# A decoder layer on one core: three of twelve context chunks weighed by products of halves

## The chip, the cores and the metric

The kernel runs on one core of a Trainium2 chip, as one launch. The time is the device time of that launch in microseconds. A core has TensorE (PE, matrix products into PSUM), VectorE (DVE), ScalarE (ACT), GpSimd (POOL) and SyncE (SP, which issues the transfers here). Each engine works through its own list of instructions in order, and the lists wait for each other by semaphores.

## The reference

One decoder layer in float32 over 32 sequences of 56 tokens with 128 features: a self-attention of Gaussian weights whose centres come from an LSTM, a cross-attention with 16 heads of 64 over a context of 1500 rows per sequence, and a feed-forward layer with four experts, each over a normalised input and added to it. The change touches the cross-attention alone:

```python
q = (Q @ WQ).reshape(N, ql, HEADS, DK)
k = (K @ WK).reshape(N, kl, HEADS, DK)
v = (V @ WV).reshape(N, kl, HEADS, DV)
compat = jnp.einsum('nqhk,nlhk->nhql', q, k) / math.sqrt(DK)
weights = jax.nn.softmax(compat, axis=3)
attn = jnp.einsum('nhqk,nkhv->nqhv', weights, v).reshape(N, ql, HEADS * DV)
return attn @ WO + bO
```

Here Q is the normalised token stream, and K and V are both the context.

## The kernel before, in words

A short first part does the self-attention and folds the weights: WQ with WK into one 128x128 matrix per head (`qk_w`) and WV with WO into another (`vo_w`), so that scores are products of the folded query with the raw context, and the weighted sum is taken of the raw context rows. Then come 32 batches, one per sequence, in 16 pairs; batch b = 2i + k is the k-th of pair i. Even batches have k = 0, odd ones k = 1. Pairs 0, 14 and 15 are written out, pairs 1 to 13 are a hardware loop (`sequence`, L286). The feed-forward layer ends the program.

The 1500 context rows of a batch are cut into 12 chunks of 125, and 16 heads times 56 tokens make 896 columns, in two halves of 448 (a PSUM bank each). The work on one batch is spread over two periods. In the period of batch b, TensorE weighs the 12 chunks of batch b and, between the weighings, makes the scores of batch b + 1. Step j of the period is: weigh chunk j, then scores of chunk j + 1, each half by half.

- Scores (`scores`, L689; the matmul is L699): query and context are split into a high part, rounded to the fp32r format, and a low remainder, and three fp32r products (high by high, high by low, low by high) are added in PSUM. ScalarE copies the scores into a ring of buffers (`keep_scores`, L977; the copy is L984), and VectorE keeps a running maximum (`run_maximum`, L1276; L1284).
- At the start of a period TensorE turns the maximum of the batch (`turn_max`, L703; L713), VectorE reduces it, and TensorE spreads it again (L721). VectorE subtracts it from each chunk (L1298), ScalarE takes the exponential in place (`exponential`, L986; L990). `SUBS_AT` and `EXPS_AT` say in which step each chunk is treated; the last two chunks come in step 5.
- GpSimd adds the chunks 0 to 11 one after the other into `prob_sum` (L443): eleven sums a batch, of 125x896 each. I number them by the chunk that they add, 1 to 11.
- Weighing (`weigh`, L724; the matmul is L733) is a plain f32 matmul of the context chunk with the exponentials; the profile shows each f32 matmul as two records. All 12 add up in two PSUM banks, and at the end of the period ScalarE and VectorE copy them out.

Into the steps from 6 on smaller pieces of TensorE are put by the table `PLACES` (L224), one word per step and one letter per place (after the first half of the weighing, after the second, after the first half of the scores, after the second): t turns a piece of the context of the batch after next, p projects weighted sums of the pair before, q makes queries for a later pair, s makes the totals of the exponentials for four heads by one-column products with a vector of ones (L580). Two PSUM banks are shared by these pieces in turn, and each waits until the piece before it in its bank has been read. ScalarE and VectorE have pieces of their own that answer to them: the high part of the turned context (L910), the queries (L968) and their split (ScalarE L975, VectorE L1273 in `query_lo`), reciprocals of the totals (L1310), and the scaled sum over heads (`add_heads`, L1312). The weighing waits with

```python
if half == 0 or j == 0:
    need(pe, "prob_done", step_count(b, j, half))
m = mm(usum_ps[:, half, :], ctx_nat[k][:, j, :], kept(k, j)[:, half, :], start=(j == 0), stop=(j == CH - 1))
```

The turn of the maximum waits for the last running maximum, and for the last reader of its bank.

## Time and profile before

| what | us |
|---|---|
| runs, median of 3 (lowest to highest) | 1574.97 (1573.03 to 1577.52) |
| profiled execution, its own time | 1572.63 |
| its span in the profile | 1570.9 |
| PE busy in the span | 1513.6 |
| DVE busy | 1124.2 |
| ACT busy | 904.8 |
| POOL busy | 792.8 |

The profile is of one execution. Its span goes from the first to the last instruction, and the launch's own time is 1.7 us more. PE is the engine that multiplies, PEld its loads of weights, which run beside the products. A matmul's busy time overlaps that of the next one, so what one costs is read from the distance between starts. Lines are those of the kernel before.

### The profile page before, as it was taken

The page shows a single profiled execution, that of the slowest core. Times are in us where ns is not written, and L with a number is a line of the kernel's source. Part 1 is how long each engine was busy: PE and PEld are TensorE (multiplying, and loading weights), DVE is VectorE, ACT ScalarE, POOL GpSimd, SP SyncE. Part 2 cuts the span into 40 slices and gives each one's busy share as a digit, 9 for nine tenths or more (in the row PEclk, how much of TensorE's full clock was granted, in tenths as well). Part 3 has the DMA queues.
Part 4 walks back from the last instruction along what each step waited for, and adds up shares of the span by engine and source line. Part 5 has one row for each costly group of instructions (what it writes and reads, how often), then busy time and mean ns, then how long its engine had stood idle before and what let it go on. Part 6 is the DMA issues. An engine that isn't in the chain of part 4 may idle for free.

```text
span 1570.9 us, 25257 instructions
## 1 busy us (share of the span) xinstructions
PE 1513.6 (96%) x7599; PEld 1091.9 (70%) x7599; DVE 1124.2 (72%) x1816; ACT 904.8 (58%) x1238; POOL 792.8 (50%) x407
## 2 busy tenths in 40 slices
PE   5897999999999999999999999999999999999897
PEld 3446767777777777777777777777777777777485
DVE  3338785868686868777786868686868686987756
ACT  4235675666666666666566666566666666665421
POOL 2002374555556565656555555555555556665611
PEclk9998998999999999999999999999999999999999
DMA  4100011100000000000001000100000000110000
GB/s 152 39 6 15 1 40 40 39 29 38 26 38 28 39 38 39 39 39 39 39 39 39 39 39 39 39 39 36 38 27 38 26 38 32 40 40 20 0 1 24
DMA packets 15251, 54.92 MB, mean 35 GB/s; under 512 B 1111, under 2 KB 6314, under 8 KB 15214
## 3 DMA queue, kind: packets, MB, share of 16 engines
q1 hardware_dynamic: 15214, 54.46, 9.2%
q8 instruction: 20, 0.33, 0.1%
q14 instruction: 17, 0.14, 0.0%
HBM read 53.54 MB, written 0.92 MB: 35 GB/s over the span
## 4 chain that ended last, share of the span: by engine, by line
PE 81%; DVE 9%; ACT 5%; issue 3%; POOL 1%; DMA 0%; DVEq 0%; POOLq 0%; ACTq 0%
PE ps L733 33%; PE ps L699 27%; PE ps L589 3%; PE ps L594 3%; PE ps L580 3%; DVE arena L1298 3%; PE ps L573 3%; PE ps L792 2%; ACT arena L990 2%; PE ps L713 2%; PE ps L511 1%; POOL arena L443 1%; ACT arena L890 1%; PE ps L721 1%; DVE arena L1284 1%
## 5 line engine op out<-in xcount | busy, mean ns | idle before, releaser
L1284 DVE TENSOR_TENSOR arena<-arena,ps 125x896 f32<-125x896 f32 x336 | 363.9, 1083 | 98.2 <-PE ps L699 98.0
L443 POOL TENSOR_TENSOR arena<-arena,ring 125x896 f32<-125x896 f32 x192 | 417.7, 2175 | 17.4
L699 PE MATMUL ps<-q_hi,ctxT_hi 128*125 128x448 f32 x768 | 400.5, 522 | 2.4 <-ACT arena L984 1.0
L443 POOL TENSOR_TENSOR arena<-arena 125x896 f32<-125x896 f32 x112 | 236.9, 2115 | 316.4 <-ACT arena L990 307.4
L733 PE MATMUL ps<-ring,ctx_nat 125*128 125x448 f32 x768 | 345.3, 546 | 0.0
L984 ACT ACTIVATE ring<-ps 125x896 f32<-125x896 f32 x192 | 176.3, 918 | 239.2 <-PE ps L733 148.9
L699 PE MATMUL ps<-q_hi,ctxT_lo 128*125 128x448 f32 x768 | 281.7, 367 | 0.0
L699 PE MATMUL ps<-q_lo,ctxT_hi 128*125 128x448 f32 x768 | 281.6, 367 | 0.0
L733 PE MATMUL ps<-arena,ctx_nat 125*128 125x448 f32 x576 | 242.9, 544 | 2.5
L1298 DVE TENSOR_TENSOR ring<-ring,ps 125x896 f32<-125x896 f32 x192 | 202.0, 1081 | 0.0
L699 PEld LDWEIGHTS ps<-q_hi,ctxT_hi 128*125 128x125 f32 x768 | 144.2, 188 | 64.2 <-issue 47.3
L699 PEld LDWEIGHTS ps<-q_lo,ctxT_hi 128*125 128x125 f32 x768 | 144.9, 189 | 60.1 <-issue 55.1
L990 ACT ACTIVATE ring<-ring 125x896 f32<-125x896 f32 x192 | 175.2, 945 | 1.5
L733 PEld LDWEIGHTS ps<-arena,ctx_nat 125*128 125x128 f32 x576 | 105.5, 189 | 84.9 <-issue 52.0
L984 ACT ACTIVATE arena<-ps 125x896 f32<-125x896 f32 x144 | 132.5, 920 | 49.1 <-PE ps L733 15.6
L733 PEld LDWEIGHTS ps<-ring,ctx_nat 125*128 125x128 f32 x768 | 135.5, 191 | 34.2 <-issue 28.3
L443 POOL TENSOR_TENSOR arena<-x_halves,arena 125x896 f32<-125x896 f32 x16 | 33.8, 2112 | 241.1 <-ACT arena L990 241.1
L1298 DVE TENSOR_TENSOR arena<-arena,ps 125x896 f32<-125x896 f32 (+1 forms) x160 | 150.1, 988 | 3.7 <-PE ps L721 3.7
L699 PEld LDWEIGHTS ps<-q_hi,ctxT_lo 128*125 128x125 f32 x768 | 142.8, 186 | 13.7
L990 ACT ACTIVATE arena<-arena 125x896 f32<-125x896 f32 (+1 forms) x160 | 139.1, 874 | 17.4 <-DVE arena L1298 14.0
L910 ACT ACTIVATE ctxT_hi<-ps 128x500 fp32r<-128x500 f32 x96 | 56.0, 583 | 105.4 <-PE ps L573 105.3
L1310 DVE RECIPROCAL sum_recip<-ps 112x4 f32<-112x4 f32 x64 | 11.7, 183 | 110.5 <-PE ps L580 110.5
(204 smaller groups left out, 1923.8 us busy)
## 6 DMA issues: line engine op xcount, KB each, us to landing
ctx_raw<-in_ctx_dram SPq DMA_DIRECT2D x32, 750.0 KB
ctx_nat<-in_ctx_dram SPq DMA_DIRECT2D x32, 750.0 KB
w_sb<-in_L_ffn_W_dram SPq DMA_DIRECT2D x1, 1024.0 KB
resid<-in_x_dram SPq DMA_DIRECT2D x1, 896.0 KB, 6.5
out_dram<-ctx_raw SPq DMA_DIRECT2D x4, 224.0 KB, 2.5
ctx_raw<-in_L_xattn_WQ_dram SPq DMA_DIRECT2D x1, 512.0 KB
w_sb<-in_L_xattn_WK_dram SPq DMA_DIRECT2D x1, 512.0 KB
w_sb<-in_L_xattn_WV_dram SPq DMA_DIRECT2D x1, 512.0 KB
```

The lines of the kernel that those rows point to most:

```text
L443: g.tensor_tensor(summed, chunk[0] if j == 1 else summed, chunk[j], ALU.add).then_inc(s["prob_added"], 1)
L573: m = tr(ps[:, bank, c * CR:(c + 1) * CR], ctx_in[k][:, which * TG + c, :], ident[0:CR, 0:CR])
L580: m = mm(ps[0:TOK, bank, n:n + 1], prob_sum[:, 4 * which + n].rearrange("p b q -> p (b q)"), ones[0:CR, 0:1], start=True, stop=True)
L589: m = mm(ps[0:TOK, bank, n * D:(n + 1) * D], u_sum[:, h].rearrange("p b q -> p (b q)"), vo_w[:, h, :], start=True, stop=True)
L594: m = mm(ps[:, bank, n * TOK:(n + 1) * TOK], qk_w[:, 4 * which + n, :], xT[:, bass.ds(pair, 1), :].rearrange("p k t -> p (k t)"), start=Tr ...
L699: m = mm(score_ps[j % 2][:, half, :], cx[k][:, rows], q[k][:, cols], start=(n == 0), stop=(n == 2))
L733: m = mm(usum_ps[:, half, :], ctx_nat[k][:, j, :], kept(k, j)[:, half, :], start=(j == 0), stop=(j == CH - 1))
L910: a(ctxT_hi[k][:, which * MC:(which + 1) * MC], ps[:, bank, 0:MC], ACT.Copy).then_inc(s["ctxT_hi_done"], 1)
L984: a(kept(k, j), score_ps[j % 2], ACT.Copy).then_inc(s["copied"], 1)
L990: a(kept(k, j)[:, part], kept(k, j)[:, part], ACT.Exp, scale=SCALE).then_inc(s["prob_done"], 1)
L1284: v.tensor_tensor(run_max, kept(k, 0) if j == 1 else run_max, score_ps[j % 2], ALU.max).then_inc(s["maxed"], 1)
L1298: v.tensor_tensor(kept(k, j)[:, part], kept(k, j)[:, part], ps[0:CR, SIDE + part.start:SIDE + part.stop, 0:HALF], ALU.subtract).then_inc(s ...
```

## The change

In chunks 7, 9 and 11 of the batches of pairs 0 to 13, weighing is done as the scores are, by fp32r products of halves: context high by exponential high, context low by exponential high, context high by exponential low. Each half of 448 columns takes three products, so a chunk has six in place of two f32 matmuls. The high half of the exponentials is a copy by ScalarE (`high_probability`), the low half a subtraction by GpSimd (`low_probability`), both into one buffer that the next split chunk reuses, so that the copy waits until the split chunk before has been weighed. The halves of the three context chunks are made by GpSimd once a batch (`context_halves`), behind the last weighing of the batch before. On TensorE both high products of both halves go first, and the two with `p_lo` last, behind a wait.

Two pieces of VectorE in even batches move: the query's low half from step 9 to step 10, and the last addition of `add_heads` (now `finish_heads`) to the end of the period. In odd batches the four totals (s) move from steps 9 and 10 to steps 10 and 11. Memory for the new buffers comes from `xnorm`, which loses its own space: it lies in the late ring for the first two uses, and for the third in two groups that take turns. `rows_b` moves into the arena.

```diff
+    SPLIT = (7, 9, 11)
+    NS = len(SPLIT)
...
-        xnorm = sb("xnorm", [TOK, PAIRS, D])
+        p_hi, p_lo = [sb(name, [CR, 2, HALF], F32R) for name in ("p_hi", "p_lo")]
+        ctx_hi, ctx_lo = [sb(name, [CR, NS, D], F32R) for name in ("ctx_hi", "ctx_lo")]
...
-                  ".... .... .... .... .... .... t... t.q. t.q. q.qs sss. ....")
+                  ".... .... .... .... .... .... t... t.q. t.q. q.q. .sss s...")
...
+        LOW_AFTER = {7: 7, 9: 9, 11: 11}
...
+        def split_chunks(i, k):
+
+            return () if isinstance(i, int) and i >= PAIRS - 2 else SPLIT
+
+        def split_count(b, j):
+
+            return NS * b + SPLIT.index(j) + 1
+
+        def halves_free(b, j):
+
+            n = SPLIT.index(j)
+            return CH * b + (SPLIT[n - 1] + 1 if n else 0)
...
+            def context_halves(i, k):
+
+                nb = 2 * i + k
+                chunks = slice(SPLIT[0], SPLIT[-1] + 1, SPLIT[1] - SPLIT[0])
+                need(pool, f"nat_in{k}", 16 * (i + 1))
+                need(pool, "weighted", CH * nb)
+                g.tensor_tensor(ctx_hi[:], ctx_nat[k][:, chunks, :], ones[0:CR, None, :].to_broadcast((CR, NS, D)), ALU.mult).then_inc(s["ctx_hi_done"], 1)
+                need(pool, "ctx_hi_done", nb + 1)
+                g.tensor_tensor(ctx_lo[:], ctx_nat[k][:, chunks, :], ctx_hi[:].bitcast(F32), ALU.subtract).then_inc(s["ctx_lo_done"], 1)
+
+            def low_probability(b, k, j):
+
+                need(pool, "prob_hi_done", split_count(b, j))
+                g.tensor_tensor(p_lo[:], kept(k, j), p_hi[:].bitcast(F32), ALU.subtract).then_inc(s["prob_lo_done"], 1)
...
+                    if j in LOW_AFTER and LOW_AFTER[j] in split_chunks(i, k):
+                        low_probability(b, k, LOW_AFTER[j])
...
+                if split_chunks(i, k):
+                    context_halves(i + k, 1 - k)
...
+                if j in split_chunks(i, k):
+                    n = SPLIT.index(j)
+                    if half == 0:
+                        if n == 0:
+                            need(pe, "ctx_lo_done", b + 1)
+                        need(pe, "prob_hi_done", split_count(b, j))
+                    for cx in (ctx_hi, ctx_lo):
+                        mm(usum_ps[:, half, :], cx[:, n, :], p_hi[:, half, :], start=False, stop=False)
+                    if half == 1:
+                        need(pe, "prob_lo_done", split_count(b, j))
+                        for part in range(2):
+                            m = mm(usum_ps[:, part, :], ctx_hi[:, n, :], p_lo[:, part, :], start=False, stop=(j == CH - 1))
...
+            def high_probability(b, k, j):
+
+                need(act, "prob_done", step_count(b, j))
+                need(act, "weighted", halves_free(b, j))
+                a(p_hi[:], kept(k, j), ACT.Copy).then_inc(s["prob_hi_done"], 1)
...
                 for j in range(CH):
+                    if j > SPLIT[0] and j + 1 in split_chunks(i, k):
+                        high_probability(b, k, j + 1)
                     if j:
                         side_copies(i, k, j - 1, (1, 2, 3))
                     side_copies(i, k, j, (0,))
                     if j and not last:
                         keep_scores(b + 1, 1 - k, j)
+                    if j == SPLIT[0] - 2 and split_chunks(i, k):
+                        high_probability(b, k, SPLIT[0])
...
+                if count == 3:
+                    need(dve, "xT_ps", 2 * GROUPS + q - 1 if q > 1 else 0)
...
-                if which == 3:
-                    need(dve, "head_added", H * (pair + 1))
-                    v.tensor_tensor(tile, tile, odd_heads[:], ALU.add).then_inc(s["x2_done"], 1)
+
+            def finish_heads(pair):
...
-                    if j == (6 if k else 9) and not last_pair:
+                    if j == (6 if k else 10) and not last_pair:
                         query_lo(i + 1, k)
...
+                if k == 0 and not (isinstance(i, int) and i == 0):
+                    finish_heads(i - 1)
```

How the lists change is seen at three places. First GpSimd in the odd batch of pair 0 from sum 5 on (`wo_raw` is chunk 5, `ring6` to `ring11` are chunks 6 to 11); the loop has the same order with register arithmetic between. Before:

```order
L443 TENSOR_TENSOR arena<-arena,wo_raw 125x16x56
L443 TENSOR_TENSOR arena<-arena,ring6 125x16x56
L443 TENSOR_TENSOR arena<-arena,ring7 125x16x56
L443 TENSOR_TENSOR arena<-arena,ring8 125x16x56
L443 TENSOR_TENSOR arena<-arena,ring9 125x16x56
L443 TENSOR_TENSOR arena<-arena,ring10 125x16x56
L443 TENSOR_TENSOR arena<-arena,ring11 125x16x56
L448 TENSOR_TENSOR resid<-resid,bO_b 112x1024
```

After (`late_ring` holds chunks 6 to 11):

```order
L485 TENSOR_TENSOR arena<-arena,wo_raw 125x16x56
L485 TENSOR_TENSOR arena<-arena,late_ring 125x16x56 x2
L470 TENSOR_TENSOR p_lo<-late_ring,p_hi 125x896
L485 TENSOR_TENSOR arena<-arena,late_ring 125x16x56 x2
L470 TENSOR_TENSOR p_lo<-late_ring,p_hi 125x896
L485 TENSOR_TENSOR arena<-arena,late_ring 125x16x56 x2
L470 TENSOR_TENSOR p_lo<-late_ring,p_hi 125x896
L492 TENSOR_TENSOR resid<-resid,bO_b 112x1024
L463 TENSOR_TENSOR ctx_hi<-ctx_nat0,ones 125x384
L465 TENSOR_TENSOR ctx_lo<-ctx_nat0,ctx_hi 125x384
```

Behind sums 7, 9 and 11 stands now a subtraction for `p_lo`, and the batch ends with two pieces for the next batch's context halves.

Second TensorE at the end of the same odd batch, from the first totals on (`ones,arena`), with weighings (`ring,ctx_nat`) and scores (`q_hi` and `q_lo`). Before:

```order
L580 MATMUL ps<-ones,arena 112x1 x4
L733 MATMUL ps<-ring,ctx_nat 128x448
L580 MATMUL ps<-ones,arena 112x1 x4
L733 MATMUL ps<-ring,ctx_nat 128x448
L580 MATMUL ps<-ones,arena 112x1 x4
L699 MATMUL ps<-q_hi,ctxT_hi 125x448
L699 MATMUL ps<-q_lo,ctxT_hi 125x448
L699 MATMUL ps<-q_hi,ctxT_lo 125x448
L580 MATMUL ps<-ones,arena 112x1 x4
L699 MATMUL ps<-q_hi,ctxT_hi 125x448
L699 MATMUL ps<-q_lo,ctxT_hi 125x448
L699 MATMUL ps<-q_hi,ctxT_lo 125x448
```

After, from the first totals on, which stand right behind weighing 10 (products of `p_hi` belong to weighing 11):

```order
L627 MATMUL ps<-ones,arena 112x1 x4
L746 MATMUL ps<-q_hi,ctxT_hi 125x448
L746 MATMUL ps<-q_lo,ctxT_hi 125x448
L746 MATMUL ps<-q_hi,ctxT_lo 125x448
L627 MATMUL ps<-ones,arena 112x1 x4
L746 MATMUL ps<-q_hi,ctxT_hi 125x448
L746 MATMUL ps<-q_lo,ctxT_hi 125x448
L746 MATMUL ps<-q_hi,ctxT_lo 125x448
L627 MATMUL ps<-ones,arena 112x1 x4
L785 MATMUL ps<-p_hi,ctx_hi 128x448
L785 MATMUL ps<-p_hi,ctx_lo 128x448
L627 MATMUL ps<-ones,arena 112x1 x4
```

The first totals stood ahead of weighing 10 and stand behind it now, and the last have moved into the split weighing 11, which goes on behind them with two high products and the two of `p_lo`.

Third VectorE in an even batch of the loop, from the query's low half in step 9 on in the list before (L1273; L1328 and L1330 are additions of heads, L1334 the last addition):

```order
L1273 TENSOR_TENSOR q_lo<-arena,q_hi 128x896
L216 REGISTER_ALU x2
L1330 SCALAR_TENSOR_TENSOR resid<-ps,sum_recip,resid 112x128
L216 REGISTER_ALU
L1328 SCALAR_TENSOR_TENSOR odd_heads<-ps,sum_recip,odd_heads 112x128
L216 REGISTER_ALU
L1330 SCALAR_TENSOR_TENSOR resid<-ps,sum_recip,resid 112x128
L216 REGISTER_ALU
L1328 SCALAR_TENSOR_TENSOR odd_heads<-ps,sum_recip,odd_heads 112x128
L216 REGISTER_ALU
L1334 TENSOR_TENSOR resid<-resid,odd_heads 112x128
L216 REGISTER_ALU x2
```

After, from the last addition of a head on (L1358 is the running maximum, L1347 the query's low half, L1411 the last addition, L1364 the reduction that opens the next period):

```order
L1402 SCALAR_TENSOR_TENSOR odd_heads<-ps,sum_recip,odd_heads 112x128
L223 REGISTER_ALU x2
L1358 TENSOR_TENSOR arena<-arena,ps 125x896
L223 REGISTER_ALU
L1347 TENSOR_TENSOR q_lo<-arena,q_hi 128x896
L223 REGISTER_ALU x2
L1358 TENSOR_TENSOR arena<-arena,ps 125x896
L223 REGISTER_ALU
L1411 TENSOR_TENSOR resid<-resid,odd_heads 112x128
L223 REGISTER_ALU
L1364 TENSOR_REDUCE max_all<-ps 112x4
```

The query's low half stood ahead of the additions of step 9 and stands behind the running maximum of step 10 now; the last addition stood ahead of that maximum and stands behind the one of step 11.

## Rows read from the trace of the kernel before

**Rows 1.** Page, part 1: busy time, share of the span and instructions of each engine.
```profile
PE 1513.6 (96%) x7599; PEld 1091.9 (70%) x7599; DVE 1124.2 (72%) x1816; ACT 904.8 (58%) x1238; POOL 792.8 (50%) x407
```

**Rows 2.** Windows (even, odd batch): stretch, its us; busy us of PE, PEld, DVE, ACT, POOL; PEclk.
```profile
756.54:796.21 39.67, 39.59 (x181) 28.48 (x181) 32.90 (x48) 24.79 (x30) 23.20 (x11) 1.00 0.10 39
796.21:839.16 42.95, 42.87 (x213) 31.75 (x213) 29.12 (x35) 27.13 (x34) 24.08 (x11) 1.00 0.09 36
```

**Rows 3.** Timeline of PE, one chunk: start, busy time (us), engine, line, operation, count.
```profile
805.00 1.67 PE L733 MATMUL ps<-arena,ctx_nat 125*128 125x448 f32 x4
806.16 0.72 PE L699 MATMUL ps<-q_hi,ctxT_hi 128*125 128x448 f32 x1
806.72 0.36 PE L699 MATMUL ps<-q_lo,ctxT_hi 128*125 128x448 f32 x1
...
807.74 1.67 PE L733 MATMUL ps<-arena,ctx_nat 125*128 125x448 f32 x4
```

**Rows 4.** Timeline of PE, odd batch: both halves of weighing 7, first half of weighing 9.
```profile
819.10 0.92 PE L733 MATMUL ps<-ring,ctx_nat 125*128 125x448 f32 x2
...
820.28 0.92 PE L733 MATMUL ps<-ring,ctx_nat 125*128 125x448 f32 x2
...
827.20 0.92 PE L733 MATMUL ps<-ring,ctx_nat 125*128 125x448 f32 x2
```

**Rows 5.** Groups by form: busy us, mean ns (or x count: ns min/median/max, first, last start).
```profile
L975 ACT ACTIVATE q_hi<-arena 128x896 fp32r<-128x896 f32 x32 | 30.1, 940 | 0.0
L1273 DVE TENSOR_TENSOR q_lo<-arena,q_hi 128x896 fp32r<-128x896 f32 x32 | 35.9, 1121 | 1.1 <-ACT q_hi L975 1.1
L443 POOL TENSOR_TENSOR arena<-arena,ring x192: 2076/2105/3018, 192.9 to 1489.0; 125x896 f32<-125x896 f32 x192
L733 PEld LDWEIGHTS ps<-ring,ctx_nat 125*128 125x128 f32 x768 | 135.5, 191 | 34.2 <-issue 28.3
```

**Rows 6.** Timelines: GpSimd sum 8 and VectorE in an odd batch; sums 6, 7, even batch.
```profile
817.56 2.97 POOL L443 TENSOR_TENSOR arena<-arena,ring 125x896 f32<-125x896 f32 x1
817.49 1.08 DVE L1273 TENSOR_TENSOR q_lo<-arena,q_hi 128x896 fp32r<-128x896 f32 x1
773.55 4.30 POOL L443 TENSOR_TENSOR arena<-arena,ring 125x896 f32<-125x896 f32 x2
```

**Rows 7.** Timelines, even batch: weighing of chunks 7 and 9 (PE), scores kept (ACT).
```profile
780.33 0.92 PE L733 MATMUL ps<-ring,ctx_nat 125*128 125x448 f32 x2
788.38 1.67 PE L733 MATMUL ps<-ring,ctx_nat 125*128 125x448 f32 x4
790.37 0.92 ACT L984 ACTIVATE ring<-ps 125x896 f32<-125x896 f32 x1 [2.04 <-DVE arena L1284]
```

**Rows 8.** Timelines, end of an even batch: last scores, turn of the maximum; last maximum.
```profile
794.50 0.36 PE L699 MATMUL ps<-q_hi,ctxT_lo 128*125 128x448 f32 x1
796.21 0.42 PE L713 MATMUL ps<-ident,arena 125*112 125x125 f32 x2
794.99 1.09 DVE L1284 TENSOR_TENSOR arena<-arena,ps 125x896 f32<-125x896 f32 x1 [0.87 <-PE ps L699]
```

**Rows 9.** Windows and one PE row: clock of TensorE (PEclk) around the sums of chunk totals.
```profile
249.90 1.00 PE L580 MATMUL ps<-ones,arena 125*112 125x1 f32 x8 [0.95 <-ACT arena L968]
250.66:260.90 10.24, 10.24 (x32) 7.32 (x33) 1.64 (x4) 0.92 (x1) 0.00 (x0) 0.50 0.00 0
830.93:834.34 3.41, 3.41 (x25) 2.87 (x25) 1.45 (x3) 0.55 (x1) 0.00 (x0) 1.00 0.00 0
1493.11:1496.53 3.42, 3.42 (x11) 3.03 (x10) 0.04 (x1) 0.00 (x0) 0.00 (x0) 0.50 0.02 5
```

**Rows 10.** Timelines, first batch: last six sums on GpSimd, weighing of chunks 9, 11.
```profile
192.95 13.36 POOL L443 TENSOR_TENSOR arena<-arena,ring 125x896 f32<-125x896 f32 x6
204.81 0.54 PE L733 MATMUL ps<-ring,ctx_nat 125*128 125x448 f32 x1
210.25 0.92 PE L733 MATMUL ps<-ring,ctx_nat 125*128 125x448 f32 x2
```

More of the change, by code:

```diff
@@ L120, in decoder_layer @@
         ring.append(wo_raw[0:CR].rearrange("p f n -> p (f n)")[:, 0:HQ].rearrange("p (a b) -> p a b", a=2))
-        ring += [sb(f"ring{n}", [CR, 2, HALF])[:] for n in range(len(ring), CH)]
+        late_ring = sb("late_ring", [128, (CH - len(ring)) * HQ])
+        ring += [late_ring[0:CR, n * HQ:(n + 1) * HQ].rearrange("p (a b) -> p a b", a=2) for n in range(CH - len(ring))]
+        xnorm_first = late_ring[0:TOK, 0:PAIRS * D].rearrange("p (k d) -> p k d", k=PAIRS)
         first_odd = x_halves[0:CR].bitcast(F32).rearrange("p (a b) -> p a b", a=2)
@@ L730, in weigh @@
                         need(pe, f"nat_in{k}", 16 * (i + 1))
-                if half == 0 or j == 0:
-                    need(pe, "prob_done", step_count(b, j, half))
-                m = mm(usum_ps[:, half, :], ctx_nat[k][:, j, :], kept(k, j)[:, half, :], start=(j == 0), stop=(j == CH - 1))
+                if j in split_chunks(i, k):
[10 more added lines that the diff above has]
+                            m = mm(usum_ps[:, part, :], ctx_hi[:, n, :], p_lo[:, part, :], start=False, stop=(j == CH - 1))
+                else:
+                    if j == half == 0 and isinstance(i, int) and i == PAIRS - 2 and k == 0:
+                        need(pe, "ctx_lo_done", b + 1)
+                    if half == 0 or j == 0:
+                        need(pe, "prob_done", step_count(b, j, half))
+                    m = mm(usum_ps[:, half, :], ctx_nat[k][:, j, :], kept(k, j)[:, half, :], start=(j == 0), stop=(j == CH - 1))
                 if half == 1:
@@ L1079, in period @@
                         a(b1_r[0:E, 0, :], b1_sb[:], ACT.Copy).then_inc(s["b1_hi_done"], 1)
-                assert not slot_work(i, k, CH - 1) or last
+                assert last or all(what == "sums" for what, _, _ in slot_work(i, k, CH - 1))
             sequence(act, period)
@@ L1331, in add_heads @@
                     m.then_inc(s["head_added"], 1)
-                if which == 3:
-                    need(dve, "head_added", H * (pair + 1))
-                    v.tensor_tensor(tile, tile, odd_heads[:], ALU.add).then_inc(s["x2_done"], 1)
+            def finish_heads(pair):
+                tile = resid[:, bass.ds(pair * D, D)]
+                need(dve, "head_added", H * (pair + 1))
+                v.tensor_tensor(tile, tile, odd_heads[:], ALU.add).then_inc(s["x2_done"], 1)
             route_count = [0]
@@ L1521, in _ @@
             add_heads(PAIRS - 1, 3, Y_BANK)
+            finish_heads(PAIRS - 1)
             need(dve, "x2_done", PAIRS)
```

19 lines of the change are left out of this document (12 added, 7 removed).

## Prediction

> **What bounds the kernel now.** I read the busy shares first, then one even and one odd batch by windows, then the timeline of each engine there, and last the waits. TensorE is busy for 96% of the span and GpSimd for 50% [rows 1]. In the middle of the run TensorE is busy for all but 0.08 us of an even batch and of an odd one, at full clock, while VectorE works 32.9 of 39.7 us, ScalarE 24.8 and GpSimd 23.2 [rows 2]. So a microsecond taken from TensorE's stream is a microsecond off the batch, as long as nothing that TensorE waits for comes later. The reader should look at three things: the price of a product at TensorE, the moment when each new half is ready, and who already arrives just in time.
>
> **What a chunk's weighing costs.** From one weighing to the next are 2.74 us [rows 3]: a weighing of two f32 matmuls (four records) and six score products of fp32r, each 448 columns. The last five score products and the way to the next weighing take 807.74 - 806.72 = 1.02 us, 0.204 us each; six take 1.22, which leaves 1.52 us for the f32 weighing. The change replaces it, in 84 of the 384 chunks (3 chunks, 28 batches), by six fp32r products of the same 448 columns: 1.22 us. Each such chunk saves 0.29 us, all of them 24.5 us, if no product waits. The trace has no fp32r product with ctx_hi as weights; the loads of weights of ctx_nat, 128 columns wide, take 191 ns [rows 5] and hide behind 204 ns, so I price it like a score product. The Trainium skill ("TensorE: Matmul & The Clock Gate", Back-to-back issue gap) gives a matmul alone N / 2.4 + 2.5 ns, which as an estimate is 189 ns here, 1.14 us a chunk and 32 us in all. The rows have 204 ns for 448 columns, so the measurement decides.
>
> **The new work on the other engines.** ScalarE gets three copies of 896 columns a batch at 0.94 us, by the one fp32r copy of that size [rows 5]: 2.8 us, 27.6 of 39 us. Two of them sit in front of pieces that TensorE could wait for. The first delays exponentials 10 and 11, the copy of the turned context and the copy of score chunk 6 by 0.94 us; scores 8, which need that copy, stand behind the whole of weighing 7. GpSimd gets three subtractions of 896 columns at 2.11 us, the median of its sums of that size, whose longest is 3.02 [rows 5], and two pieces of 384 columns, by proportion 0.9 us each (an estimate from 2.11): 23.2 + 8.1 = 31.3 us of a batch. The last two run between the end of a batch's weighing and the first sum of the next, in the 16 us that GpSimd is idle in a batch [rows 2]. VectorE gets nothing; two pieces move. No DMA is added; the waits on ctx_lo are met four chunks early.
>
> **Odd batches, chunk 7.** The low half stands on GpSimd behind sum 7, where sum 8 stood. Sum 8 started at 817.56 and took 2.97 us instead of 2.11, because VectorE subtracted the query (two inputs in SBUF) from 817.49 to 818.57 [rows 6]; that piece is not moved in odd batches. So the low half is ready at 820.53, and with 0.13 us from one engine's end to TensorE's start (796.08 to 796.21 in [rows 8]) TensorE can go on at 820.66. It gets there earlier: weighing 7 starts at 819.10, and the second half of it at 820.28 [rows 4]; less 0.76 us for one f32 half, the turn between them takes 0.42. Four high products and the turn end at 819.10 + 0.82 + 0.42 = 820.34. It waits 0.32 us, so this chunk costs 0.03 us more than before. Behind this wait stand the next scores and everything of the batch.
>
> **Odd batches, chunks 9 and 11.** Sums 8, 9 and the low half of 9 follow at 2.19 us each (2.11 and a gap of 0.08) and end at 827.1; TensorE reaches weighing 9 at 827.2 [rows 4] and wants that half after four products and a query piece, past 828. The half of 11 is the sixth piece behind that of 7 and is ready at 833.7; the batch ended at 839.16 [rows 2], and its last two products start near 838. Both chunks save 0.29. The odd batch gains 0.58 - 0.03 = 0.55 us.
>
> **Even batches.** Sum 7 ends at 777.85 [rows 6], its low half at 780.04; TensorE wants it at 780.33 + 0.82 + 0.42 = 781.57 [rows 7], 1.4 us later. The half of 9 is ready at 786.6 and wanted at 788.38 - 0.29 + 0.82 = 788.9 [rows 7]. Both chunks save 0.29. Chunk 11 is different. The batch ends with the turn of the maximum, which needs VectorE's last maximum, which needs the last score product: started at 794.50, maximum 794.99 to 796.08, turn at 796.21 [rows 8], 1.71 us in all. TensorE's own way is 0.20 + 1.52 = 1.72: a dead heat, and no wait stands in the profile. With the weighing at 1.22 TensorE arrives 0.28 us early and waits for VectorE. So chunk 11 gains nothing in an even batch. Its low half can come late for free: ScalarE's copy for chunk 9's place (790.37, 0.92 us, 0.29 earlier now) [rows 7] is followed by the high half until 791.9, the low half until 794.1, or 795.0 if the moved query piece overlaps it, and the last products would end at 795.5; the turn cannot start before 796.21 - 0.58 = 795.63. The even batch gains 0.58 us.
>
> **Pair 0.** Its even batch has no projections, so TensorE runs ahead of GpSimd. The six sums end at 206.31, 2.25 us apart [rows 10]. In the new order the low half of 9 is the eleventh piece and takes that place: ready at 206.44, wanted at 204.81 - 0.29 + 0.82 = 205.34, a wait of 1.1 us. That of 11 comes three pieces later, 213.2, and is wanted at 210.25 - 0.58 + 1.1 + 0.82 = 211.6: 1.6 us, or 2.5 with the query piece beside it. Less 0.87 saved that is 1.8 to 2.7 us lost; I take 2. Its odd batch now has a wait of 0.95 us for ScalarE between one-column sums, and then the clock is 0.50 for 10.24 us [rows 9], which costs half of that, 5.1. With the sums moved the wait falls behind a full weighing and is nearer 0.75. Ends: nothing or 5.5 us gained. I take 4, nearer the upper end, because the stretch ahead of the wait holds more columns than now.
>
> **The sum.** 13 pairs times (0.58 + 0.55) are 14.7 us; pair 0 gives 4 - 2 = 2; pairs 14 and 15 are not split, and their moved normalisation waits for a turn that ended earlier. Together 16.7 us. The profiled execution took 1572.6 us (span 1570.9), which becomes 1555.9; the median of the three runs stands 2.3 above it, so the forecast is **1558 us**. A measurement of this kernel can tell about 0.3%, 4.7 us, from no change.
>
> **Rivals.**
> 1. *Everything hides.* If GpSimd's subtraction is not slowed and VectorE's maximum starts earlier, all 24.5 us come, and pair 0 gives up to 5.5 less 2: 1547 to 1551. Against it stand sum 8's 2.97 us and the dead heat. Chance 0.13.
> 2. *The clock falls in odd batches.* This is the one that ends slower. The four one-column sums now stand from behind weighing 10 into weighing 11, with 1.63 us of other products between the first and the last instead of 2.1, and the profile has a fall after such sums and a wait. Against: in an odd batch before, the clock stayed at 1.00 through them [rows 9]. The shortest low stretch in the profile is 3.42 us at 0.50 [rows 9], 1.7 us lost; ten of these, or four of 10.24, eat the 16.7 us. A fall in each of 13 batches gives at least 1558 + 22 = 1580: chance 0.06. One to six short falls give 1560 to 1568: chance 0.13.
> 3. *GpSimd writes fp32r slower than f32.* No row has it. Nearest rows: VectorE and ScalarE take the same for both (1.08 and 0.94 us), so below 2.11 us there is nothing to expect; above, I take the contended 3.0 us for each and 0.9 more where the query overlaps. Then the odd chunk 7 waits 0.9 us more and the even chunk 11 0.7 us more: 1.6 us a pair against 1.13, 6 us lost in 13 pairs, about 1577. From 0.7 us a piece on, the gain is gone. Chance 0.12.
> 4. *The products are no cheaper.* A pitch of 0.25 us in place of 0.204 would give 1575. For it: these weights and ones with p_lo have not run. Against: fp32r score products, copies of the same shape. Chance 0.06.
>
> **The numbers.** The forecast has 0.50. Faster by over 0.3%: the forecast, rival 1, the few falls, and a little of rival 3, 0.78. Within 0.3%: most of rival 3 and of rival 4, 0.14. Slower: 0.08. The range from 1550 to 1571 holds the forecast with its bounds, the few falls and part of rivals 1 and 3.
>
> **What would show it.** Right: six products in 1.22 us where weighing 7, 9 and 11 stood; in odd batches an idle TensorE of about 0.3 us ahead of the p_lo products of chunk 7, released by GpSimd, with a subtraction of about 3 us there; in even batches about 0.3 us ahead of the turn of the maximum, released by VectorE; batches of 39.1 and 42.4 us. Wrong: PEclk below 1.00 near the sums of odd batches; p_lo subtractions well over 2.2 us elsewhere; waits ahead of chunk 9.

## The result, and the profile after

The change made the kernel slightly slower: 1579.88 us median of 20 runs against 1572.36 of 20 runs of the kernel before beside them, a ratio of 1.0045 (95% interval 1.0035 to 1.0055). The forecast was 1558, from a median of three runs; over 20 the kernel before is 2.6 us lower (1572.36 against 1574.97), so the same gain would read 1555.7 here. The profiled execution after took 1580.54 us (span 1578.8, before 1570.9); below, "before" is the execution of [rows 1 to 10].

The page's part 1 after, to be read beside [rows 1]:

```profile
PE 1512.3 (96%) x7767; PEld 1141.7 (72%) x7767; DVE 1162.3 (74%) x1816; ACT 969.0 (61%) x1322; POOL 1024.3 (65%) x549
```

TensorE issues 168 more products than before and is busy no longer, while the span is longer by 7.9 us. Where these came from is read from the starts of the batches' turns of the maximum (L713 before, L760 after):

| stretch | before, us | after, us | change |
|---|---|---|---|
| start to the first turn of the maximum | 175.70 | 179.18 | +3.48 |
| pair 0, even and odd batch | 84.96 | 85.58 | +0.62 |
| pairs 1 to 13 (26 batches) | 1074.30 | 1077.52 | +3.22 |
| pairs 14 and 15 without the last batch (not split) | 125.34 | 124.29 | -1.05 |
| last batch and tail | 110.6 | 112.2 | +1.6 |

The forecast had -14.7 where the table has +3.22, and that is where it failed. The windows view shows why. Its columns are those of [rows 2]: stretch, its us, busy us of PE, PEld, DVE, ACT, POOL, then PEclk, the granted clock of TensorE (1.00 is 2.4 GHz, 0.50 is 1.2 GHz); the last two, DMA share and GB/s, are not used here. First an even and an odd batch of pair 5, then the odd batch of pair 7 and the even one behind it:

```profile
598.03:637.58 39.55, 38.91 (x187) 29.53 (x186) 33.30 (x48) 27.19 (x33) 31.94 (x17) 1.00 0.10 39
637.58:679.65 42.07, 41.99 (x219) 32.94 (x219) 31.47 (x36) 29.25 (x37) 31.79 (x16) 1.00 0.09 37
802.41:846.43 44.02, 43.94 (x218) 34.62 (x219) 31.51 (x36) 29.27 (x37) 31.74 (x16) 0.95 0.09 35
846.43:887.28 40.85, 40.22 (x187) 30.79 (x186) 33.39 (x48) 27.18 (x33) 31.91 (x17) 0.97 0.10 38
```

At full clock the odd batch takes 42.07 us instead of 42.95, more gain than forecast (0.88 against 0.55), and the even one 39.55 instead of 39.67, less (0.12 against 0.58). The sum, 1.00 a pair and 13.0 in 13 pairs, is near the forecast's 14.7, by luck: one batch gains too much and the other too little. But in pair 7 the clock stood below 1.00, and both batches are longer than before. The same view over the low stretches (PEclk 0.50) that begin in the loop of pairs 1 to 13:

```profile
347.41:350.82 3.41, 3.41 (x15) 3.12 (x15) 0.94 (x3) 1.35 (x2) 1.36 (x2) 0.50 0.09 13
429.33:436.16 6.83, 6.83 (x28) 6.33 (x28) 2.84 (x6) 1.35 (x2) 2.00 (x2) 0.50 0.07 16
760.42:763.84 3.42, 3.42 (x15) 3.13 (x15) 0.98 (x3) 1.35 (x2) 1.47 (x2) 0.50 0.08 16
842.34:849.17 6.83, 6.83 (x28) 6.33 (x28) 2.88 (x6) 1.35 (x2) 2.00 (x2) 0.50 0.08 15
1091.52:1094.93 3.41, 3.41 (x15) 3.12 (x15) 0.84 (x3) 1.13 (x2) 1.06 (x2) 0.50 0.06 11
1255.36:1262.18 6.82, 6.82 (x28) 6.28 (x28) 3.00 (x6) 1.35 (x2) 2.00 (x2) 0.50 0.08 21
```

There were none before between 260.90 and 1493.11. These are 30.7 us at 1.2 GHz instead of 2.4; with 4.1 us of a fall that pair 0 hands on to batch 2, some 35 us, of which the batches lose about half, 16 us: 3.22 + 13.0. TensorE's timeline (start, busy time, engine, line, operation) shows what stood there when the clock fell at 842.34:

```profile
838.89 0.85 PE L627 MATMUL ps<-ones,arena 125*112 125x1 f32 x8
...
840.30 0.86 PE L627 MATMUL ps<-ones,arena 125*112 125x1 f32 x8
...
841.72 0.94 PE L627 MATMUL ps<-ones,arena 125*112 125x1 f32 x8
842.52 0.72 PE L785 MATMUL ps<-p_hi,ctx_hi 125*128 125x448 f32 x1
843.04 0.57 PE L785 MATMUL ps<-p_hi,ctx_lo 125*128 125x448 f32 x1
843.42 1.51 PE L627 MATMUL ps<-ones,arena 125*112 125x1 f32 x8
```

The engine is not idle ahead of the fall: no row has an idle time in front. It works through the moved totals, the third of which starts 2.83 us after the first, and from the first product of weighing 11 to the second are 0.52 us (842.52 to 843.04), where the same two rows are 0.29 apart in pair 5 (677.56 to 677.85). All six stretches lie like this one: they begin behind or among the totals of an odd batch, and reach into the next even one.

### The profile page after: what moved, and what is told of

It is laid out like the page before. It is cut to its first block, busy times and chain, and to the rows that moved or that the text cites. A ratio compares the mean times of both kernels' runs of the same rounds, so it can differ in the third digit from the quotient of the medians.

```text
span 1578.8 us, 26064 instructions
## 1 busy us (share of the span) xinstructions
PE 1512.3 (96%) x7767; PEld 1141.7 (72%) x7767; DVE 1162.3 (74%) x1816; ACT 969.0 (61%) x1322; POOL 1024.3 (65%) x549
## 4 chain that ended last, share of the span: by engine, by line
PE 75%; DVE 12%; ACT 4%; POOL 4%; issue 4%; DVEq 1%; DMA 0%; POOLq 0%; ACTq 0%
PE ps L746 25%; PE ps L795 22%; PE ps L785 4%; PE ps L636 4%; POOL arena L485 3%; PE ps L641 3%; PE ps L627 3%; DVE arena L1372 3%; PE ps L854 2%; PE ps L620 2%; PE ps L760 2%; DVE arena L1358 2%; PE ps L789 2%; ACT arena L1052 2%; PE ps L558 1%
## 5 line engine op out<-in xcount | busy, mean ns | idle before, releaser
L1358 DVE TENSOR_TENSOR arena<-arena,ps 125x896 f32<-125x896 f32 x336 | 363.4, 1082 | 104.5 <-PE ps L746 104.4
L485 POOL TENSOR_TENSOR arena<-arena,late_ring 125x896 f32<-125x896 f32 x192 | 418.1, 2178 | 12.7
L746 PE MATMUL ps<-q_hi,ctxT_hi 128*125 128x448 f32 x768 | 383.6, 499 | 2.1 <-ACT xT L933 0.6
L1046 ACT ACTIVATE late_ring<-ps 125x896 f32<-125x896 f32 x192 | 176.3, 918 | 244.0 <-DVE arena L1358 112.7
L1372 DVE TENSOR_TENSOR late_ring<-late_ring,ps 125x896 f32<-125x896 f32 x192 | 202.0, 1081 | 0.0
L470 POOL TENSOR_TENSOR p_lo<-late_ring,p_hi 125x896 fp32r<-125x896 f32 x84 | 178.7, 2128 | 23.2 <-ACT p_hi L1058 21.1
L795 PE MATMUL ps<-late_ring,ctx_nat 125*128 125x448 f32 x432 | 191.0, 540 | 0.0
L1052 ACT ACTIVATE late_ring<-late_ring 125x896 f32<-125x896 f32 x192 | 175.2, 945 | 1.5
L463 POOL TENSOR_TENSOR ctx_hi<-ctx_nat,ones 125x384 fp32r<-125x384 f32 x29 | 29.0, 999 | 101.8 <-PE ps L789 101.8
L795 PEld LDWEIGHTS ps<-late_ring,ctx_nat 125*128 125x128 f32 x432 | 76.4, 190 | 20.9 <-issue 17.2
```

Of the source, the lines that this page charges most:

```text
L470: g.tensor_tensor(p_lo[:], kept(k, j), p_hi[:].bitcast(F32), ALU.subtract).then_inc(s["prob_lo_done"], 1)
L485: g.tensor_tensor(summed, chunk[0] if j == 1 else summed, chunk[j], ALU.add).then_inc(s["prob_added"], 1)
L746: m = mm(score_ps[j % 2][:, half, :], cx[k][:, rows], q[k][:, cols], start=(n == 0), stop=(n == 2))
L1046: a(kept(k, j), score_ps[j % 2], ACT.Copy).then_inc(s["copied"], 1)
L1052: a(kept(k, j)[:, part], kept(k, j)[:, part], ACT.Exp, scale=SCALE).then_inc(s["prob_done"], 1)
L1358: v.tensor_tensor(run_max, kept(k, 0) if j == 1 else run_max, score_ps[j % 2], ALU.max).then_inc(s["maxed"], 1)
```

## The experiments

Each kernel was timed beside the kernel before on the same chip; ratios are to that, with 95% intervals. The loop's time is the stretch of pairs 1 to 13 (26 batches) in the run's own profile, to be held against 1074.30 before and 1077.52 after.

| kernel | ratio (interval) | loop, us | even, odd batch at full clock |
|---|---|---|---|
| the change | 1.0045 (1.0035 to 1.0055) | 1077.5 | 39.55, 42.07 |
| totals back | 0.9982 (0.9968 to 0.9997) | 1065.7 | 39.57, 42.41 |
| totals alone | 1.0004 (0.9990 to 1.0017) | 1082.4 | 39.65, 42.93 |
| query back | 1.0047 (1.0026 to 1.0067) | 1077.5 | 39.10, 42.1 |
| totals spread | 0.9986 (0.9969 to 1.0003) | 1066.1 | 39.59, 42.40 |
| both back | 0.9929 (0.9906 to 0.9953) | 1059.7 | 39.15, 42.37 |
| totals late, query back | 0.9897 (0.9877 to 0.9918) | 1056.7 | 39.08, 42.07 |
| both back, early halves | 0.9909 (0.9887 to 0.9931) | 1059.5 | 39.11, 42.37 |
| products issued again | 0.9967 (0.9952 to 0.9981) | 1067.7 | 39.52, 42.49 |
| two chunks | 0.9870 (0.9849 to 0.9891) | 1059.1 | 39.11, 42.35 |
| from pair 1 | 0.9838 (0.9815 to 0.9861) | 1055.2 | 39.08, 42.07 |
| chunks 5, 7, 9 | 1.0189 (1.0163 to 1.0215) | 1103.5 | 40.28, 44.50 |
| totals late, early halves | 0.9891 (0.9868 to 0.9914) | 1056.7 | 39.1, 42.1 |

Loop and batches are of one profiled execution of each kernel. The mean granted clock is there for every run: 0.973 to 0.981 in the 20 of the change, 0.969 to 0.978 in the nine of "query back", and 0.983 to 0.994 in each run of the other kernels and of the kernel before beside them. So the lower clock of the change and of "query back" is not that of one execution each; where it falls, the profiles alone show.

Theory A was that the totals' new place lets the clock fall; theory B that waits in even batches, behind the moved query piece, eat the gain; theory C that the memory that changed places slows the start.

### Totals back

```diff
-                  ".... .... .... .... .... .... t... t.q. t.q. q.q. .sss s...")
+                  ".... .... .... .... .... .... t... t.q. t.q. q.qs sss. ....")
```

> The changed kernel with one edit: in odd batches the four one-column totals go back to the places that they had before the change (the first behind chunk 9, the last before weighing 11). Theory A (the clock falls because the totals moved in among shorter weighings): the six falls behind the totals of odd batches are gone, about 30 us at 0.50, so 15 us come back; the first total may wait up to 0.3 us for GpSimd's sum 11, 4 us in all: 1564 to 1570, ratio to before 0.995 to 0.998. Theory B (waits in even batches and at GpSimd eat the gain): 1578 to 1582, the falls matter little. Theory C (the prologue's moved memory): 1578 to 1582 too, with the loop's batches as fast as before the edit.

Measured: 0.9982, just above theory A's range and far from the other two. All six falls in the loop are gone; the loop went from 1077.5 to 1065.7 us. So the place of the totals decides, in one edit. What was expected of the odd batch was right in size and wrong in reason. It takes 42.41 us instead of 42.07, but no total waited for GpSimd: sum 11 ended and the first total started 0.12 us later. The time is at the batch's end, by TensorE's timeline:

```profile
675.41 0.37 PE L746 MATMUL ps<-q_hi,ctxT_lo 128*125 128x448 f32 x1
...
676.44 0.57 PE L789 MATMUL ps<-p_lo,ctx_hi 125*128 125x448 f32 x2
677.14 1.06 PE L760 MATMUL ps<-ident,arena 125*112 125x125 f32 x8
```

From the last score product to the turn of the maximum are 1.73 us, VectorE's last maximum and the ways to and from it, as in even batches [rows 8]; the two p_lo products need only 0.41 of the 0.70 us ahead of the turn. So with the totals ahead of the last scores, chunk 11 gains nothing in an odd batch either. In the change's place one set of totals, 0.72 us, stands inside weighing 11 and fills that wait: the move bought 0.34 us a batch and paid for it with the clock.

### Totals alone

```diff
-                  ".... .... .... .... .... .... t... t.q. t.q. q.qs sss. ....")
+                  ".... .... .... .... .... .... t... t.q. t.q. q.q. .sss s...")
```

(In the kernel before; nothing is split. The edit also loosens an assertion, which gives no instruction.)

> The kernel before with one edit: the four totals of odd batches stand where the change puts them; nothing is split. Theory A in its simple form (the place of the totals makes the falls): falls at 0.50 behind the totals in 4 to 8 of 14 odd batches, 1.7 to 5 us lost in each, 1578 to 1595. Theory A in its narrow form (only the totals among shortened weighings fall): no new fall, 1571 to 1574, ratio 0.999 to 1.001. Theory B: 1571 to 1574.

Measured: 1.0004, between the two forms of the theory. The profile has three new falls behind totals, fewer than the four to eight expected; in its windows view:

```profile
499.98:506.81 6.83, 6.83 (x25) 5.04 (x25) 2.09 (x4) 1.35 (x2) 0.00 (x0) 0.50 0.05 8
916.41:923.23 6.82, 6.82 (x24) 4.99 (x24) 2.25 (x5) 1.35 (x2) 0.00 (x0) 0.50 0.05 9
1332.83:1339.66 6.83, 6.83 (x23) 4.96 (x24) 2.69 (x5) 1.35 (x2) 0.00 (x0) 0.50 0.05 12
```

They cost the loop 8.1 us (1082.4). Pair 0 gave 6 us back: its odd batch took 42.92 us instead of 48.90, without the fall of 10.24 us that [rows 9] show. So in this execution the place alone, without the split, is enough for falls; with the shorter weighings there are twice as many (one profiled execution of each). The granted clock of its 12 runs, 0.987 to 0.993, is not below that of the kernel before beside them, 0.985 to 0.994: pair 0 lost a fall while the loop got some, and this run is the weakest of the evidence for the totals. What the move did to pair 0 is what the prediction hoped for.

### Query back

```diff
-                    if j == (6 if k else 10) and not last_pair:
+                    if j == (6 if k else 9) and not last_pair:
```

> The changed kernel with one edit: in even batches VectorE's query_lo is issued at step 9 again and not at step 10. Theory B (the even batches' waits eat the gain): the idle 0.56 us of TensorE before the turn of the maximum goes to 0.1 or less, 14 times 0.45 us, 1572 to 1575. Theory A: the falls stay, about 15 us; at best the 6 us of the waits come back, 1574 to 1580, and if the piece meets a low half at step 9 instead, 1579 to 1582.

Measured: 1.0047, no change against the kernel after, yet the mechanism of theory B is there. In the change VectorE's query piece (L1347) at step 10 starts while GpSimd subtracts the low half of chunk 11, takes 1.82 us, and the last maximum (L1358) starts behind it. Timelines of GpSimd, VectorE and TensorE in the kernel after:

```profile
633.40 2.10 POOL L470 TENSOR_TENSOR p_lo<-late_ring,p_hi 125x896 fp32r<-125x896 f32 x1 [1.25 <-ACT p_hi L1058]
634.63 1.82 DVE L1347 TENSOR_TENSOR q_lo<-arena,q_hi 128x896 fp32r<-128x896 f32 x1
636.37 1.07 DVE L1358 TENSOR_TENSOR arena<-arena,ps 125x896 f32<-125x896 f32 x1
...
637.58 1.06 PE L760 MATMUL ps<-ident,arena 125*112 125x125 f32 x8 [0.56 <-DVE arena L1358]
```

The waits view of the kernel after and of this one, columns: for whom, us in total, times, longest:

```profile
PE ps L760 <- DVE arena L1358: 8.8, 14, 1.4
```

```profile
PE ps L760 <- DVE arena L1358: 0.8, 1, 0.8
```

Even batches fell to 39.10 us, 0.45 less, 5.9 us in 13. But the clock took it back: ten low stretches in the loop instead of six, 47.8 us instead of 30.7. Two of them:

```profile
670.58:677.40 6.82, 6.82 (x27) 6.23 (x27) 3.33 (x6) 1.35 (x2) 2.00 (x2) 0.50 0.10 25
1005.08:1011.91 6.83, 6.83 (x27) 6.26 (x27) 3.26 (x6) 1.35 (x2) 2.01 (x2) 0.50 0.11 32
```

As long as the totals stand where they do, a wait taken away elsewhere gains nothing here.

### Totals spread

```diff
-                  ".... .... .... .... .... .... t... t.q. t.q. q.q. .sss s...")
+                  ".... .... .... .... .... .... t... t.q. t.q. q.qs .s.s .s..")
```

> The changed kernel with one edit: in odd batches the four totals stand apart, one behind chunk 9's last score half, two in chunk 10 with one score half or weighing half between, one behind the first half of weighing 11 as far as places allow (places 9.3, 10.1, 10.3, 11.1). Theory A: with at least one full half between any two the falls are fewer than six, or none: 1564 to 1572. If the falls come from the shorter weighings of 9 and 11 whatever the totals do: 1575 to 1582. Theory B: 1578 to 1582.

Measured: 0.9986, inside theory A's range and the same as with the totals back, and no fall in the loop. The odd batch takes 42.40 us. One fall behind totals is left, from 1411.47 to 1414.88 in the odd batch of pair 14, which is not split: its last totals start at 1410.87. So standing apart makes falls rarer and does not rule them out.

### Both back

The edits of "totals back" and "query back" together.

> The changed kernel with its two moves undone: the totals in their places of before, query_lo of even batches at step 9; the split of the three chunks stays. If the place of the totals makes the falls and the place of query_lo the wait before the turn of the maximum (theory A, refined by the first four runs), the two add up: odd batches 42.41 us (as with the totals alone put back), even batches 39.11 (as with query_lo alone put back), no fall in the loop, 14.7 us of 13 pairs, less some 2 to 4 in the prologue: 1560 to 1565, ratio 0.991 to 0.995. If a fall comes from the shorter even batch instead (rival: less work, lower clock), 1568 to 1580.

Measured: 0.9929, the two add up as expected: 39.15 and 42.37 us, no fall in the loop behind pair 0's, 1059.7 us. In the loop 1074.3 - 1059.7 = 14.6 us are gained, the number of the prediction (14.7) by other terms: in the odd batch chunk 7 gains its 0.29 us, where a loss of 0.03 was forecast, and chunk 11 gains nothing, where 0.29 was.

### Totals late, query back

```diff
-                  ".... .... .... .... .... .... t... t.q. t.q. q.q. .sss s...")
+                  ".... .... .... .... .... .... t... t.q. t.q. q.q. ss.s s...")
-                    if j == (6 if k else 10) and not last_pair:
+                    if j == (6 if k else 9) and not last_pair:
```

> As the run before, but the totals start one place after sum 11 is ready for sure and keep two halves of other products inside: the first in the middle of chunk 10, one half weighing to the second, two score halves to the third, two products to the fourth. Theory A, distance decides: no falls, and no wait for GpSimd, so odd batches 42.08 and even ones 39.11: 1556 to 1561, ratio 0.989 to 0.992. If falls come back in some batches with this order: 1562 to 1575.

Measured: 0.9897, 1557.95 us. The last set of totals stays inside weighing 11, the others begin earlier with both score halves between the second and the third. Windows of an even and an odd batch:

```profile
588.98:628.06 39.08, 38.88 (x188) 29.53 (x186) 33.31 (x48) 27.19 (x33) 31.53 (x17) 1.00 0.10 39
628.06:670.13 42.07, 41.99 (x218) 32.98 (x219) 30.82 (x36) 29.30 (x37) 32.20 (x16) 1.00 0.09 37
```

Against "query back" this is one edit, one letter of the table moved by two places. There ten low stretches began in the loop; here none does, the end of pair 0's fall apart, and the odd batch keeps its 42.07 us. The granted clock of every run says it too: 0.969 to 0.978 there, 0.987 to 0.989 here.

### Early halves

The kernel "both back" with one more edit: `context_halves(0, 0)` on GpSimd moved from behind the powers of layer norm 2 to ahead of those of the decay weights (`wsum`).

> As the first run of this set, with the first two context pieces of GpSimd (both halves for batch 0, 0.99 us each) issued before the decay weights' powers and not behind layer norm 2. Theory of the prologue: these two pieces stretched two or three of VectorE's 0.34 us normalisations to 1.03 to 1.15 us, 2.2 us late, and moved the first score stage; the first turn of the maximum then comes near 176.5 and not 178.9, 2.2 us less than the first run of this set, if they do not hold a step of the recurrence instead (up to 1 us each). Rival: the prologue differs by the clock alone; no change.

Measured: 0.9909 against 0.9929, intervals that overlap; the profile decides. In the kernel after, VectorE normalises for the last two groups in 4.35 us, by GpSimd's two first pieces beside it (timelines of both):

```profile
148.21 4.35 DVE L1204 TENSOR_SCALAR late_ring<-resid,meanvar,rstd 112x128 f32<-112x128 f32 x8
149.39 0.98 POOL L463 TENSOR_TENSOR ctx_hi<-ctx_nat,ones 125x384 fp32r<-125x384 f32 x1
150.45 0.99 POOL L465 TENSOR_TENSOR ctx_lo<-ctx_nat,ctx_hi 125x384 fp32r<-125x384 f32 x1
```

With the pieces early, at 25.43 and 26.51 us where GpSimd is idle for 105 us behind them, the same eight instructions take 2.36 us, as they did before the change:

```profile
148.78 2.36 DVE L1204 TENSOR_SCALAR late_ring<-resid,meanvar,rstd 112x128 f32<-112x128 f32 x8
151.05 1.08 DVE L1347 TENSOR_TENSOR q_lo<-arena,q_hi 128x896 fp32r<-128x896 f32 x1
```

The first turn of the maximum came at 175.28 us instead of 178.45. Two of the 3.2 us are these pieces; with the rest goes a low stretch of the start (151.54 to 158.36), which is gone too, and no run takes the two apart.

### Products issued again

```diff
+                for _ in range(again):
+                    mm(score_ps[j % 2][:, half, :], ctxT_hi[k][:, rows], q_hi[k][:, cols], start=True, stop=True)
...
-                            scores(b + 1, 1 - k, j + 1, half)
+                            scores(b + 1, 1 - k, j + 1, half, int(k == 1 and j == CH - 2))
```

> The changed kernel, with work added and nothing moved: in odd batches the first score product of each half of chunk 11 is issued twice (the second start writes the same result), two products of 448 columns more between the totals, 0.41 us a batch by 0.204 each, 6 us in all. Theory A: the falls behind the totals stop, 15 us come back against 6: 1569 to 1573, faster with more work. Rival (the falls come from something else, a wait or the sums themselves): 1584 to 1588.

Measured: 0.9967, faster than the change by 0.8% with more work in it. The odd batch grew by the two products, to 42.49 us:

```profile
633.26:675.75 42.49, 42.41 (x220) 33.34 (x221) 31.45 (x36) 29.27 (x37) 31.79 (x16) 1.00 0.09 36
```

Of the falls behind totals one is left (1331.41 to 1334.82); the loop is 9.8 us shorter than the change's. Nothing was moved and no wait was taken away (VectorE's 14 waits at the turn still sum to 8.8 us), so it is neither the totals' order nor a wait as such, but what TensorE does among them. The two products also make each odd batch 0.42 us longer and so shift every later one; that this one execution was spared the falls by luck is unlikely, since all 12 runs have a granted clock of 0.987 to 0.991. The Trainium skill ("TensorE: Matmul & The Clock Gate", Part 1: The HAM clock gate) says that the clock follows how busy the engine has lately been; this run agrees with the direction: one fall instead of six with 0.41 us more work a batch. "Query back", with a wait less and more falls, does not fit it so simply, and the busy time of the profile doesn't show it: the low stretches are busy to the last hundredth.

### Two chunks, from pair 1, and chunks 5, 7, 9

All three start from "totals late, query back". Two chunks:

```diff
-    SPLIT = (7, 9, 11)
+    SPLIT = (7, 9)
```

(`LOW_AFTER` goes with it, here and in the run with chunks 5, 7 and 9.)

> As the kernel with the totals from the middle of chunk 10 on and query_lo at step 9 (ratio 0.990), with chunks 7 and 9 alone split and chunk 11 weighed in f32. If chunk 11 gains nothing in an even batch because the turn of the maximum waits for VectorE's last maximum: even batches stay at 39.1 us, odd ones go from 42.08 to 42.37, 4 us lost in all, ratio 0.992 to 0.993. If it gains there too: even batches 39.4 us, 8 us lost, ratio 0.995.

Measured: even batches 39.11 us, so chunk 11 gains nothing there, as predicted; odd ones 42.35. The total was better than expected (0.987, not 0.992): pair 0 took 36.10 and 43.40 us instead of 37.71 and 45.64, since its low half of chunk 11 came too late and a fall stood in its odd batch.

From pair 1:

```diff
-            return () if isinstance(i, int) and i >= PAIRS - 2 else SPLIT
+            return () if isinstance(i, int) and (i == 0 or i >= PAIRS - 2) else SPLIT
...
-            context_halves(0, 0)
```

(with the counts of the semaphores lowered by pair 0's).

> As the kernel with the totals from the middle of chunk 10 on and query_lo at step 9, with pair 0 not split: the first context halves are made at the end of batch 1, so nothing of theirs stands beside layer norm 2 either. Theory: batch 0 back at 36.06 us (from 37.71), the first turn of the maximum at 175.5 to 176.5 (from 179.4), batch 1 loses at most 0.87; 4 us less, 1552 to 1556, ratio 0.986 to 0.989. Rival (the prologue and pair 0 are ruled by where the clock falls): no change within 2 us, ratio 0.989 to 0.991.

Measured: 0.9838, 1548.01 us, the fastest of all, 27 us under the kernel before beside it (1575.21) and below the range of the theory. Batch 0 is back as expected, 36.07 us. The odd batch of pair 0 took 43.35 us where the kernel that this one starts from took 45.64: 2.3 us gained where a loss was allowed for, and the clock no longer falls there. The first turn came at 174.30 us, earlier than expected. This kernel keeps the moved memory and its first turn is 1.4 us ahead of that of the kernel before, with 3.4 us less of low clock in front of it, so nothing is left of theory C. Windows of an even and an odd batch, then of pair 0:

```profile
578.44:617.52 39.08, 38.88 (x188) 29.54 (x186) 33.30 (x48) 27.19 (x33) 31.53 (x17) 1.00 0.10 39
617.52:659.59 42.07, 41.99 (x218) 32.96 (x219) 30.84 (x36) 29.28 (x37) 32.20 (x16) 1.00 0.09 37
174.30:210.37 36.07, 36.00 (x149) 25.17 (x150) 28.07 (x30) 24.42 (x29) 26.39 (x12) 1.00 0.00 1
210.37:253.72 43.35, 43.08 (x213) 31.77 (x212) 29.25 (x35) 29.91 (x40) 26.20 (x12) 1.00 0.09 36
```

Chunks 5, 7 and 9:

```diff
-    SPLIT = (7, 9, 11)
+    SPLIT = (5, 7, 9)
```

> As the kernel with the totals from the middle of chunk 10 on and query_lo at step 9, with chunks 5, 7 and 9 split and 11 not. Even batches: all three save where the dead heat at the end is kept, 38.8 us instead of 39.1, 4 us in all. Odd batches: a third low half stands ahead of sum 11, which ends 2.1 us later, and the totals wait for it, 1 to 1.7 us a batch, 14 to 24 us, and each wait stands next to one-column products, where the clock can fall: 1565 to 1585, slower than the kernel it starts from. Rival (sum 11 has 2 us in hand): 1553 to 1556.

Measured: 1.0189 (1604.19 us), slower than expected, beyond the range, and for another reason. Even batches did not gain but lost, and the totals did not wait. TensorE waits for the low halves themselves, in the waits view

```profile
PE ps L789 <- POOL p_lo L470: 43.7, 44, 1.3
```

1.14 us at chunk 5 in the even batch from 603.99 on, 1.03 and 0.84 at chunks 5 and 7 in the odd one behind it: GpSimd comes to chunk 5 later than TensorE wants it, and the third piece stands ahead of the other two. No clock fell in pairs 1 to 13 but for the end of pair 0's fall.

### Totals late, early halves

"Totals late, query back" with the edit of "early halves".

> As the kernel with the totals from the middle of chunk 10 on and query_lo at step 9, with the first context halves of GpSimd issued before the powers of the decay weights (pair 0 stays split). By the same edit on the other order (178.45 to 175.28 at the first turn of the maximum): 3 us less, 1553 to 1557, ratio 0.987 to 0.989; what it gives beyond that is the clock in the tail, 2 to 4 us either way.

Measured: 0.9891 (1557.23 us) against 0.9897, which the intervals don't tell apart. The first turn of the maximum came at 177.54 us instead of 179.43, the 1.9 us of the two pieces and not the 3 expected: the start had 13.7 us of low clock in both profiles.

## Why the prediction was wrong, point by point

- **What a chunk's weighing costs: right.** Where nothing stands between them, the six products of halves are 0.205 us apart, 1.22 us a chunk. GpSimd's 84 subtractions, which write fp32r, average 2.13 us, next to 2.11 for its f32 sums [rows 5]. The rivals on the product's price and on the fp32r writes are out. (The second one's 1577 us would be 1579 by the sum's own terms; nothing rests on it.)
- **"The clock falls in odd batches": the step that failed.** The prediction saw the mechanism and priced it, and gave it 0.06 in its slow form and 0.13 in its short one; its sum puts the clock of pairs 1 to 13 at nothing. Against a fall it took one row of the order before, 1.00 through the totals [rows 9]. The row is right, and in that execution holds for all 13 odd batches of the loop, but it was taken for evidence about another order, in which the work among the totals is shorter. Six falls came, not short ones only but of 3.4 and 6.8 us in equal parts, and they cost 16 us, more than the 13.0 that the split chunks gained there. "Totals back", "totals late" against "query back", and the products issued again show that it is this.
- **"Even batches": the gain of 0.58 was right only with the query piece in its old place.** The moved query piece was weighed only for what it does to GpSimd. The other direction was left out: GpSimd had started first, so VectorE's piece took 1.82 instead of 1.08 us, the last maximum came later, and with it the turn. 0.45 us of the 0.58 were lost (39.55 against 39.10 with the piece back). That chunk 11 gains nothing in even batches is shown by two chunks.
- **"Odd batches, chunk 7": wrong side again.** The low half on GpSimd started at 658.78 us, 0.08 ahead of VectorE's query piece. It took 2.15 us, and VectorE's piece 3.03 (both timelines of the kernel after):

```profile
658.78 2.15 POOL L470 TENSOR_TENSOR p_lo<-late_ring,p_hi 125x896 fp32r<-125x896 f32 x1
```

```profile
658.86 3.03 DVE L1347 TENSOR_TENSOR q_lo<-arena,q_hi 128x896 fp32r<-128x896 f32 x1
```

  In [rows 6] VectorE was 0.07 us ahead and GpSimd's sum took 2.97. The predicted wait of 0.32 us did not come, the batch gained three times 0.29, and VectorE had time for the longer piece.
- **"Pair 0": half right.** Its even batch lost 1.84 us where 2 was taken. Its odd batch gained 1.21, not 4: the clock fell there twice, 217.70 to 221.12 and 258.66 to 268.90. What was said for taking nearly all of the 5.5 held in "totals alone", where the clock stayed up (42.92 us), and not in the change.
- **Left out: the start and the end.** The sum had no term for the first context halves, though they were in the list of GpSimd. They stood beside the last normalisations of layer norm 2 and cost 2 of the 3.5 us there. Nor had it one for the end, 1.6 us longer: among the last batch's totals the clock was low for 6.83 us (1497.70 to 1504.53) instead of 3.42 [rows 9], and half of the difference is 1.7 us, an estimate. Another low stretch there (1470.39 to 1473.81) cost little, since "from pair 1" is without it and its end takes 112.0 us too. No run tests why the clock is lower there.

The sum without clock was within 2 us of the loop's, 13.0 at the change's places and 14.6 in "both back", but in both by errors that cancel. "Totals late, query back" takes the 1558 us of the forecast, and that is luck too: its loop gained 17.6 us, not 14.7, and its start lost 3.7 that the sum did not have.

## What to carry to other kernels

Where TensorE's stream has a place with very short products, work taken out around it or moved toward it can cost more in clock than it saves; read PEclk there after every change, and when it falls, try the short products apart or behind longer ones before giving up the gain. When two engines meet on one resource, ask which starts first, and price the loss on either side with what is queued behind it. A saving counts only up to the next thing that the same step waits for, so put other work into that gap.

## What the runs showed that was not expected

The clock of TensorE fell to 0.50 with no idle time ahead of it, and adding 0.41 us of products to an odd batch made the loop 9.8 us shorter. Taking a wait out of even batches made the falls in odd ones more: ten stretches and 47.8 us instead of six and 30.7. The falls took some batches and left others with the same order alone; no run here shows why one and not the next. That the totals' surroundings decide is shown; by what in them the clock falls stays open.

GpSimd and VectorE hold each other up by who starts first, in either direction: with VectorE's two-input piece 0.07 us ahead GpSimd's took 2.97 us instead of 2.11 [rows 5, 6], with GpSimd 0.08 us ahead VectorE's took 3.03 instead of 1.08. The Trainium skill ("SBUF — State Buffer", SBUF: two separate sides) states this: the one that starts first keeps the shared ports for its whole instruction, and the other waits. The trace agrees, and shows that the normalisations of layer norm 2, one tensor in and one out, are held up as well: three of the eight took 1.03 to 1.15 us instead of 0.34.
